# Two transformer layers on one core: the stages' unread TensorE products taken out, layer 1 in a renewed order, layer 0's fills first

## The chip, the core and the metric

The kernel runs on one core of a Trainium2 chip. The core's engines work side by side, each through its own queue in order: TensorE (PE) multiplies, VectorE (DVE), ScalarE (ACT) and GpSimd (POOL) compute elementwise, SyncE (SP) issues the DMAs. They wait for each other by semaphores only. The metric is the device time of one execution in microseconds.

## The reference

Eight sequences of 512 tokens with 256 channels go through four sublayers, each `x = layernorm(x + f(x))`:

```python
x = L0_attn_x                                  # (8, 512, 256)
x = layernorm(x + L0_attn(x))                  # 16 heads of 16, rotary, causal softmax
x = layernorm(x + L0_ffn(x))                   # top-1 of 8 experts per token, exact gelu
x = layernorm(x + L1_attn(x))                  # window of 128, plus 64 pooled latents, gated
x = layernorm(x + L1_ffn(x))                   # one expert of 8 per sequence, relu
```

In layer 0 a head's scores are `q k^T / 4` under a causal mask; each token is sent to the expert whose gate is largest. In layer 1 every token sees the 128 tokens up to itself, and a second attention over 64 pooled tokens is mixed in by a gate; the sequence's mean picks its expert.

## The kernel before, in words

The program has three stages one behind the other, with a barrier between: `layer0_attention` (0 to about 556 us of the profile), `experts` (to 718) and `layer1`. The two attention stages go through eight batches (b, one sequence each) with software pipelining. Their order is written as numbers: `schedule0` and `schedule1` give each item of each batch a time, in units of one group of four heads, sort the items, and every engine walks the same sorted list and does its own part of it. `SHIFTED` and `MOVED` add a small amount to the time of a kind of item, `front0` (with `AHEAD0`) and `front1` replace the times of the first items. So a number in these tables moves an item in every engine's queue.

Per batch of an attention stage: `turn_x`/`x_in` transpose the rows (layer 1; in layer 0 `xt` loads them transposed), `qk` projects, `rope` and `sum` rotate (layer 0), `hi`, `rest`, `mid` and `lo` split q and k into three bf16 parts, `park` writes the parts to DRAM, and `stack` reads them back as stacked operands of 96 rows. For each of four head groups `max` makes score tiles on TensorE and their row maxima on VectorE (11 units a group in layer 0, 5 in layer 1), `split` cuts the maxima into bf16 parts, `turn`/`turned` transpose them, `send` puts them into rows 96 to 98 of the stacked q, `exp` makes the transposed scores again and ScalarE's exponentials of them, and `values` multiplies by v. `ones` fills rows 96 to 127 of the stacks, once per stack, before the first `send` or `exp`. Then `turn_o`/`norm`, in layer 1 the latent branch (`rkv`, `rq`, `bd`, `rvr`, `ls`, `lt`, `r`), `gate` and `mix`, then `turn_a`, `out`, `add`, the layer norm, and in layer 1 the expert: `turn_z`, `rl`, `choose`, `near`, `h`, `up`, `fin`. In layer 0 `logit`, `pick`, `rank` and `scatter` send each row to a list in DRAM that is sorted by expert; `experts` works 39 tiles of 128 rows from it, and layer 1 gathers its rows from the experts' output.

What the change and the steps touch: `keep_busy` (L97) issues `count` products of the bf16 identity with a broadcast mask into a bank that nobody reads; it is called at nine places, 172 products in all. SyncE's first load in layer 0 is the whole of `w_qkv` (L329), then xT, and with the second batch's xT the rope table, constants and small weights (L333 to L337). VectorE's stream in layer 0 begins with a wait for the rope table, ahead of its loop (L616); its `ones` are L626 and L627. TensorE's `claim` waits until the reader of the bank's last use is done: layer 0 has two such banks and three for maxima, layer 1 three and two.

Of the kernel before, what the change touches and what calls it, by code (L numbers as in the profile page):

```python
# [94 lines left out]

def keep_busy(pe, m, bank, count):  # L97

    for _ in range(count):  # L100
        pe.matmul(bank[:, :], m["idb"][:, :], spread(m["mT0"][:, :], P, NT), start=True, stop=True)
# [80 lines left out]
def schedule0():  # L182
# [78 lines left out]
def layer0_attention(nc, m, g, a, w, ew, xs_dram, park, flat):  # L261
# [18 lines left out]
    with ExitStack() as ctx:  # L280
# [21 lines left out]
        lp = Loop(nc, ctx, ["w_in", "rope_in", "const_in", "wg_in", "wo_in", "half_set", "consts", "sqs", "roots", "normed", "root_set", "setup_steps", "xt0", "xt1", "v_set", "k_set", "q_set", "zero_set", "cleared", "held", "one_hot", "rank_ps", "scored", "exp_l", "counted", "placed", "listed", "qk_ps", "roped", "summed", "hi", "rest", "mid", "lo",  # L302
# [23 lines left out]
        with nc.Block(no_gpsimd_drain=True) as block:  # L326
            @block.sync
            def _(sp):
                sp.dma_start(w["qkv0"][:, :, :], a["qkv0"].rearrange("(c p) n -> p c n", p=P)).then_inc(lp["w_in"], 16)  # L329
                for kind, b, i, j in seq:  # L330
                    if kind == "xt":
                        if b == 1:
                            sp.dma_start(w["rope"][:, :, :], a["rope"]).then_inc(lp["rope_in"], 16)  # L333
# [59 lines left out]
            def _(pe):  # L393
# [6 lines left out]
                for kind, b, i, j in seq:  # L400
                    q, k = QS[b % 2], KS[b % 2]
                    if kind == "qk":
                        if i == 0 and j == 0:
# [113 lines left out]
                    elif kind == "turn_x":  # L517
                        if b == B - 1 and i == 0:
                            pe.wait_ge(lp["s_max"], NMAX * NG * B)
                            keep_busy(pe, m, mx[1], 10)  # L520
# [16 lines left out]
                    elif kind == "rank":  # L537
# [304 lines left out]
def experts(nc, m, g, a, w, late, xs_dram, ys_dram):  # L842

    NX, NY = 12, 4
    with ExitStack() as ctx:
# [12 lines left out]
        with nc.Block(no_gpsimd_drain=True) as block:  # L858
# [18 lines left out]
            def _(pe):  # L877
# [32 lines left out]
                keep_busy(pe, m, ps[1], 6)  # L910
# [8 lines left out]
                keep_busy(pe, m, ps[1], 24)  # L919
# [80 lines left out]

def front1():
# [14 lines left out]
    for c in range(KC):  # L1016
        time["turn_x", 1, c, 0], time["x_in", 1, c, 0] = -5.2 + 0.1 * c, -5.1 + 0.1 * c
    return time
# [115 lines left out]
def layer1(nc, m, g, ys_dram, park, out_dram):  # L1134
# [20 lines left out]
    with ExitStack() as ctx:  # L1155
# [57 lines left out]
        with nc.Block(no_gpsimd_drain=True) as block:  # L1213
# [35 lines left out]
            def _(pe):  # L1249
# [8 lines left out]
                for kind, b, i, j in seq:  # L1258
# [715 lines left out]
```

## Time and profile before

| what | us |
|---|---|
| median of 3 runs (lowest, highest) | 1327.37 (1327.31, 1329.86) |
| profiled execution | 1328.57 |
| its span, first to last instruction | 1326.8 |
| TensorE busy | 1163.5 (88%) |
| VectorE busy | 927.4 (70%) |
| ScalarE busy | 605.6 (46%) |
| GpSimd busy | 276.5 (21%) |
| granted TensorE clock, mean | 0.956 |

A row of the timeline gives start and duration in us, the engine, the line of the kernel, the operation with output and input, how many instructions are merged, and in brackets how long the engine had been idle and what ended that. PEld is the load of a weight, which overlaps.
### The profile page before, as it was taken

The page shows a single profiled execution, that of the slowest core. Times are in us where ns is not written, and L with a number is a line of the kernel's source. Part 1 is how long each engine was busy: PE and PEld are TensorE (multiplying, and loading weights), DVE is VectorE, ACT ScalarE, POOL GpSimd, SP SyncE. Part 2 cuts the span into 40 slices and gives each one's busy share as a digit, 9 for nine tenths or more (in the row PEclk, how much of TensorE's full clock was granted, in tenths as well). Part 3 has the DMA queues.
Part 4 walks back from the last instruction along what each step waited for, and adds up shares of the span by engine and source line. Part 5 has one row for each costly group of instructions (what it writes and reads, how often), then busy time and mean ns, then how long its engine had stood idle before and what let it go on. Part 6 is the DMA issues. An engine that isn't in the chain of part 4 may idle for free. (4 is left out here: it accounts for less than half of the span.)

```text
span 1326.8 us, 32573 instructions
## 1 busy us (share of the span) xinstructions
PE 1163.5 (88%) x12513; PEld 762.4 (57%) x12513; DVE 927.4 (70%) x2335; ACT 605.6 (46%) x1144; POOL 276.5 (21%) x294
## 2 busy tenths in 40 slices
PE   5399799999999998699998789898989898989875
PEld 3145466565655664399995355556565656555542
DVE  4798487877888783367777577777777677777643
ACT  1046255555556565155552135454546354635431
POOL 3201121212212011111113221032323232303113
PEclk8699899999999999799999989999999999999888
DMA  5443534435152435252211633505151515140000
GB/s 185 111 123 96 142 90 105 133 89 153 57 136 70 109 102 192 75 196 73 72 50 48 175 89 103 122 26 153 35 144 42 138 35 145 42 109 19 3 17 16
DMA packets 68264, 126.81 MB, mean 96 GB/s; under 512 B 8320, under 2 KB 58128, under 8 KB 64784
## 3 DMA queue, kind: packets, MB, share of 16 engines
q1 hardware_dynamic: 65040, 116.33, 31.7%
q0 software_dynamic: 3072, 8.41, 2.0%
q8 instruction: 101, 1.65, 0.5%
q14 instruction: 51, 0.42, 0.1%
HBM read 83.27 MB, written 40.66 MB: 93 GB/s over the span
## 5 line engine op out<-in xcount | busy, mean ns | idle before, releaser
L589 ACT ACTIVATE arena<-pair 128x512 f32<-128x512 f32 x320 | 185.2, 597 | 140.0 <-PE pair L463 134.6
L1531 ACT ACTIVATE second_probs<-pair 128x512 f32<-128x512 f32 (+1 forms) x256 | 135.6, 541 | 200.2 <-PE pair L1393 162.2
L669 DVE TENSOR_REDUCE first_maxima<-bank 128x1 f32<-128x512 f32 (+3 forms) x235 | 145.2, 634 | 20.8 <-PE bank L434 20.0
L1691 DVE TENSOR_REDUCE second_maxima<-bank 128x3 f32<-128x480 f32 (+1 forms) x160 | 105.2, 660 | 61.0 <-PE bank L1360 58.9
L456 PE MATMUL pair<-stacks 128*128 128x512 bf16 (+3 forms) x512 | 122.5, 301 | 19.9 <-DMA stacks<-first_m_turned 13.3
L431 PE MATMUL bank<-stacks 96*128 96x512 bf16 (+3 forms) x343 | 88.1, 310 | 22.2 <-DVE first_maxima L669 16.0
L1385 PE MATMUL pair<-second_q_stack,second_k_stack 128*32 128x160 bf16 (+4 forms) x2048 | 84.0, 231 | 4.0 <-ACT second_probs L1531 2.8
L669 DVE TENSOR_REDUCE first_maxima<-pair 128x1 f32<-128x512 f32 (+3 forms) x117 | 74.4, 636 | 18.3 <-PE pair L434 17.8
L463 PE MATMUL pair<-constants_bf 128*128 128x256 bf16 (+1 forms) x320 | 80.5, 251 | 0.0
L895 PEld LDWEIGHTS pair<-expert_xsT,expert_W_near 128*128 128x128 f32 x624 | 77.1, 195 | 4.7 <-ACT expert_xsT L938 2.9
L895 PE MATMUL pair<-expert_xsT,expert_W_near 128*128 128x128 f32 x624 | 78.1, 279 | 1.6 <-ACT expert_xsT L938 1.6
L927 ACT ACTIVATE expert_W_near<-stacks 128x1024 f32 x39 | 41.1, 1057 | 79.0 <-PE pair L895 63.5
L480 PE MATMUL pair<-arena,first_values 128*32 128x512 f32 (+3 forms) x1024 | 76.4, 439 | 0.7 <-ACT arena L589 0.7
L456 PEld LDWEIGHTS pair<-stacks 128*128 128x128 bf16 x512 | 43.9, 97 | 57.2 <-ACT arena L589 16.0
L814 POOL TENSOR_TENSOR first_halves<-first_halves 128x512 f32<-128x512 f32 x32 | 40.7, 1272 | 164.0 <-DVE first_halves L654 163.9
L906 PE MATMUL pair<-stacks,expert_hT 128*128 x312 | 73.9, 380 | 0.6 <-ACT expert_hT L942 0.6
L1385 PEld LDWEIGHTS pair<-second_q_stack,second_k_stack 128*32 128x32 bf16 x2048 | 42.5, 96 | 55.5 <-issue 45.2
L410 PE MATMUL bank<-first_xT,w_qkv 128*128 128x512 f32 x128 | 59.9, 611 | 9.6 <-DMA first_xT<-in_xT 6.8
L654 DVE TENSOR_TENSOR first_halves<-bank,rope 128x512 f32<-128x512 f32 x64 | 42.1, 686 | 37.1 <-PE bank L410 37.0
L1408 PE MATMUL pair<-second_probs,second_values 128*32 128x256 f32 (+1 forms) x1024 | 60.4, 356 | 3.0 <-ACT second_probs L1531 2.8
L906 PEld LDWEIGHTS pair<-stacks,expert_hT 128*128 128x128 f32 x312 | 56.2, 190 | 7.0 <-issue 1.0
L434 PE MATMUL bank<-constants_bf 128*128 128x128 bf16 (+2 forms) x235 | 59.0, 251 | 0.0
(344 smaller groups left out, 2565.4 us busy)
## 6 DMA issues: line engine op xcount, KB each, us to landing
stacks<-parked SPq DMA_DIRECT2D x96, 256.0 KB, 5.2
parked<-first_parts SPq DMA_DIRECT2D x32, 384.0 KB, 2.8
second_q_stack<-parked SPq DMA_DIRECT2D x48, 256.0 KB, 5.3
second_k_stack<-parked SPq DMA_DIRECT2D x48, 256.0 KB, 8.3
parked<-second_parts SPq DMA_DIRECT2D x30, 384.0 KB, 2.5
expert_xs<-sorted_x SPq DMA_DIRECT2D x39, 128.5 KB, 2.1
sorted_y<-expert_ys SPq DMA_DIRECT2D x39, 128.0 KB, 1.7
first_xT<-in_xT SPq DMA_DIRECT2D x8, 512.0 KB, 4.2
```

What stands on the lines that cost most here:

```text
L431: pe.matmul(mx[n % 3][:, x * wide:(x + 1) * wide], q[0:ROWS, i * GH + hh, qt * P:(qt + 1) * P], k[0:ROWS, i * GH + hh, 0:wide], start=(x = ...
L456: pe.matmul(ex[n % 2][:, lo:lo + wide], k[:, i * GH + hh, kt * P:(kt + 1) * P], q[:, i * GH + hh, kt * P:S], start=(lo == 0), stop=True, s ...
L463: ins = pe.matmul(o, m["idb"][:, :], spread(m["mT0"][:, :], P, len(heads) * len(tiles)), start=False, stop=True, skip_group_check=True)
L480: ins = pe.matmul(pv[VW * hh:VW * (hh + 1), kt * P:S], V[b % 2][:, kt, i * GH + hh, :], PT[:, slot(b, i, hh), lo:lo + S - kt * P], start=( ...
L589: act.activation(PT[:, s:s + len(heads), lo:lo + each], ex[n % 2][:, 0:len(heads) * each].rearrange("p (h q) -> p h q", h=len(heads)), ACT ...
L669: dve.tensor_reduce(nm[:, i, qt, heads[0]:heads[0] + len(heads)], mx[n % 3][:, 0:wide].rearrange("p (h k) -> p h k", h=len(heads)), AX.X, ...
L895: last = pe.matmul(pair[0][:, (j % 2) * F + n * P:(j % 2) * F + (n + 1) * P], near[:, j % 2, c, n * P:(n + 1) * P], xsT[:, j % 2, c * P:(c ...
L906: last = pe.matmul(pair[1][:, (j % 2) * F:(j % 2) * F + D], hT[:, j % 2, c, :], W2[:, c, bass.ts(e, D)], start=(c == 0), stop=(c == FC - 1))
L1385: pe.matmul(ex[n % 2][s * SUB:(s + 1) * SUB, lo:lo + wide], k[:, h, k0:k0 + SUB], q[:, h, k0:k0 + wide], start=(y == 0), stop=True, skip_g ...
L1408: ins = pe.matmul(pv[VW * hh:VW * (hh + 1), q0:q1], V[:, kt, i * GH + hh, :], PT[:, slot(b, i, hh), lo:lo + q1 - q0], start=(kt == 0), sto ...
L1531: act.activation(PT[:, s:s + len(heads), lo:lo + each], scores[:, :, 0:each], ACT.Exp, scale=SCALE).then_inc(lp["exps"], 1)
L1691: dve.tensor_reduce(nm[:, i, :, :].rearrange("p t h -> p (t h)")[:, first:end], mx[n % 2][:, 0:(end - first) * wide].rearrange("p (u k) -> ...
```

## The change

It does three things.

- **Unread products.** `keep_busy` and all its calls are removed, and with them two waits of TensorE for the last batch's maxima that stood ahead of calls.
- **Layer 0's fills first.** `ones` of the first stacks gets the time -9.9 in place of -3.1 and so becomes VectorE's first item. The wait for the rope table moves from the head of VectorE's stream to the first `rope`. The load of `w_qkv` is cut in two: the 256 columns of q first, the 512 of k and v ahead of the rope table, with a semaphore of its own (`wkv_in`) for which TensorE waits at batch 0's third `qk`.
- **Layer 1's order.** `MOVED` has new numbers, and a new table `AHEAD1` shifts six items of the front. The largest: `max` 0.397 earlier in every group, `bd` 1.463 in place of 0.092 earlier, `qk` 2 0.609 earlier, `park` 1 0.138 in place of 0.056 earlier. In sorted lists: TensorE and VectorE have two more `max` units of the next group ahead of each `split`; TensorE has `r(b,0)` and one more `max` ahead of `turn_a`, and `turn_o(b,1)` ahead of `turn_x`; in the front SyncE has `park(1,3)` ahead of `send(0,0)`, and VectorE has `ones(0,0)` ahead of `lo(1,1)`. No item is added or dropped, and GpSimd's order is the same.

```diff
-def keep_busy(pe, m, bank, count):
-    for _ in range(count):
-        pe.matmul(bank[:, :], m["idb"][:, :], spread(m["mT0"][:, :], P, NT), start=True, stop=True)
...
-                       (-0.55, "fold"), (-0.5, "fold_in"), (-3.1, "ones")):
+                       (-0.55, "fold"), (-0.5, "fold_in"), (-9.9, "ones")):
...
-                sp.dma_start(w["qkv0"][:, :, :], a["qkv0"].rearrange("(c p) n -> p c n", p=P)).then_inc(lp["w_in"], 16)
+                per_chunk = a["qkv0"].rearrange("(c p) n -> p c n", p=P)
+                sp.dma_start(w["qkv0"][:, :, 0:D], per_chunk[:, :, 0:D]).then_inc(lp["w_in"], 16)
                 for kind, b, i, j in seq:
                     if kind == "xt":
                         if b == 1:
+                            sp.dma_start(w["qkv0"][:, :, D:3 * D], per_chunk[:, :, D:3 * D]).then_inc(lp["wkv_in"], 16)
                             sp.dma_start(w["rope"][:, :, :], a["rope"]).then_inc(lp["rope_in"], 16)
...
                     if kind == "qk":
+                        if b == 0 and i == 2:
+                            pe.wait_ge(lp["wkv_in"], 16)
...
                     elif kind == "turn_x":
-                        if b == B - 1 and i == 0:
-                            pe.wait_ge(lp["s_max"], NMAX * NG * B)
-                            keep_busy(pe, m, mx[1], 10)
...
-                            keep_busy(pe, m, mx[1], 32)
...
-                dve.wait_ge(lp["rope_in"], 16)
                 for kind, b, i, j in seq:
...
                         of = i ^ j
+                        if k == 0 and j == 0:
+                            dve.wait_ge(lp["rope_in"], 16)
                         dve.wait_ge(lp["qk_ps"], 4 * b + of + 1)
...
-                keep_busy(pe, m, ps[1], 6)
                 turn_in(0)
...
-                keep_busy(pe, m, ps[1], 24)
...
+AHEAD1 = {
+    ("hi", 0, 2, 0): -0.102, ("qk", 1, 2, 0): -0.294, ("rest", 0, 0, 0): 0.328, ("rest", 0, 1, 0): -0.029,
+    ("rest", 1, 3, 0): -0.048, ("v", 0, 0, 0): -0.292,
+}
...
-    "bd": {None: -0.092}, "choose": {None: -0.007}, "g_exp": {None: 0.08}, "gather": {None: -0.036}, "h_in": {None: -0.033},
...
-    "ones": {None: -0.093}, "out": {0: 0.066}, "park": {1: -0.056}, "qk": {1: 0.001},
...
+    "bd": {None: -1.463}, "choose": {None: -0.114}, "fin": {0: -0.088}, "g_exp": {None: 0.08}, "gather": {None: -0.036},
...
+    "lt_in": {0: 0.031, 1: 0.146}, "max": {None: -0.397}, "mix": {1: -0.049}, "near": {None: 0.003}, "new": {None: -0.049},
+    "new2": {None: 0.019}, "new_x": {0: -0.073, 2: -0.056}, "norm": {1: -0.001, 2: 0.079}, "ones": {None: -0.211},
+    "out": {0: 0.066}, "park": {1: -0.138}, "qk": {0: -0.048, 1: -0.047, 2: -0.609, 3: -0.048},
+    "r": {0: -0.19, 1: 0.073, 2: 0.073, 3: 0.073}, "r_in": {0: 0.017, 1: 0.017, 2: 0.11, 3: 0.108},
...
                 pe.wait_ge(m["late_in"], 16)
-                keep_busy(pe, m, mx[1], 24)
...
-                        if b == 0 and i == 2:
-                            keep_busy(pe, m, mx[1], 28)
                         bank = claim("v", b, i)
...
                     elif kind == "turn_a":
-                        if b == B - 1 and i == 0:
-                            pe.wait_ge(lp["s_max"], NMAX * NG * B)
-                            keep_busy(pe, m, mx[1], 22)
...
                     elif kind == "turn_z":
-                        if b == B - 1 and i == 0:
-                            keep_busy(pe, m, mx[1], 16)
...
                     elif kind == "h":
-                        if b == B - 1:
-                            keep_busy(pe, m, mx[1], 10)
```

## Rows read from the trace of the kernel before

**Rows 1.** the page's busy tenths of TensorE and its granted clock in 40 slices

```profile
PE   5399799999999998699998789898989898989875
...
PEclk8699899999999999799999989999999999999888
```

**Rows 2.** stage windows: busy us and instructions of each engine, clock, DMA share, GB/s

```profile
50.00:60.00 10.00, 1.68 (x6) 0.39 (x6) 8.43 (x9) 0.00 (x0) 0.62 (x1) 0.50 0.17 41
...
965.00:1030.00 65.00, 59.88 (x958) 38.19 (x958) 48.48 (x131) 32.82 (x69) 17.21 (x16) 1.00 0.34 92
```

**Rows 3.** timeline, layer 0's front: start us, us, engine, line, operation, [idle before]

```profile
6.84 5.09 PE L410 MATMUL bank<-first_xT,w_qkv 128*128 128x512 f32 x8 [6.84 <-DMA first_xT<-in_xT]
...
10.32 0.69 DVE L654 TENSOR_TENSOR first_halves<-bank,rope 128x512 f32<-128x512 f32 x1 [9.45 <-PE bank L410]
...
11.96 1.89 DVE L654 TENSOR_TENSOR first_halves<-bank,rope 128x512 f32<-128x512 f32 x3 [0.95 <-PE bank L410]
...
45.12 1.74 DVE L662 TENSOR_TENSOR first_parts<-first_halves,first_parts 128x512 bf16<-128x512 f32 x1
...
47.76 3.47 DVE L626 MEMSET stacks<- 32x4096 int32 x1 [0.91 <-issue]
...
52.04 3.47 DVE L627 MEMSET stacks<- 32x4096 int32 x1 [0.80 <-issue]
...
58.33 0.61 PE L431 MATMUL bank<-stacks 96*128 96x512 bf16 x1 [14.35 <-DVE first_maxima L669]
```

**Rows 4.** DMA issues of the first 75 us: count, KB each, us to landing

```profile
w_qkv<-in_qkv SPq DMA_DIRECT2D x1, 768.0 KB, 4.4
...
first_xT<-in_xT SPq DMA_DIRECT2D x3, 512.0 KB, 5.4
```

**Rows 5.** timeline of TensorE: the first work behind unread products

```profile
536.24 1.97 PE L524 MATMUL bank<-constants,first_x 128*128 128x128 f32 x8 [3.24 <-DVE first_x L715]
...
557.92 2.72 PE L101 MATMUL bank<-constants_bf 128*128 128x512 bf16 x6 [6.70 <-PEq L61]
...
725.98 1.52 PE L1265 MATMUL bank<-constants,second_x 128*128 128x128 f32 x8 [2.41 <-DMA second_x<-sorted_y,place_dense]
...
763.62 3.62 PE L1332 MATMUL bank<-arena,second_xT 128*128 128x272 f32 x8 [4.92 <-DVE second_rests L1643]
```

**Rows 6.** windows of half or full clock at the seams

```profile
536.20:542.00 5.80, 5.07 (x22) 4.67 (x23) 0.00 (x0) 1.19 (x2) 0.00 (x0) 0.50 0.00 0
...
560.60:565.90 5.30, 4.80 (x21) 4.10 (x20) 0.14 (x1) 0.69 (x3) 0.00 (x0) 0.50 0.45 124
...
726.30:733.00 6.70, 5.92 (x14) 2.97 (x12) 5.06 (x14) 1.88 (x3) 4.38 (x6) 0.51 0.26 78
...
784.30:791.10 6.80, 6.10 (x119) 4.63 (x116) 5.69 (x10) 4.88 (x10) 1.70 (x1) 0.52 0.20 57
...
1291.20:1296.40 5.20, 5.20 (x12) 3.95 (x13) 0.99 (x2) 0.00 (x0) 0.00 (x0) 0.50 0.00 0
...
1303.20:1304.30 1.10, 1.08 (x8) 0.85 (x8) 0.00 (x0) 0.41 (x1) 1.06 (x1) 1.00 0.00 0
...
1311.00:1316.60 5.60, 4.01 (x13) 1.90 (x12) 0.83 (x2) 0.68 (x1) 0.00 (x0) 1.00 0.00 0
```

**Rows 7.** timeline of TensorE: four f32 instructions of 512 columns at either clock

```profile
728.28 3.75 PE L1281 MATMUL pair<-second_xT,arena 128*128 128x512 f32 x4 [0.78 <-ACT second_xT L1485]
...
1311.09 1.93 PE L1462 MATMUL bank<-second_turned,second_down_near 128*64 128x512 f32 x4
```

**Rows 8.** TensorE's waits from 840 to 1225 us: in total, times, longest

```profile
PE bank L1426 <- DVE second_normed L1737: 5.8, 5, 2.1
...
PE bank L1469 <- issue: 3.9, 8, 0.9
...
PE bank L1265 <- DMA second_x<-sorted_y,place_dense: 1.7, 2, 1.0
```

**Rows 9.** timeline of TensorE, first batch of layer 1

```profile
784.06 0.39 PE L1367 MATMUL bank<-constants_bf,second_m_parts 128*12 128x128 bf16 x4 [2.17 <-DVE second_m_parts L1705]
```

More of the change, by code:

```diff
@@ L301, in layer0_attention @@
         ends, past, late = [sb(f"ends{i}", [P, E]) for i in range(2)], sb("past", [P, MT, E]), sb("late_f", [P, MT])
-        lp = Loop(nc, ctx, ["w_in", "rope_in", "const_in", "wg_in", "wo_in", "half_set", "consts", "sqs", "roots", "normed", "root_set", "setup_steps", "xt0", "xt1", "v_set", "k_set", "q_set", "zero_set", "cleared", "held", "one_hot", "rank_ps", "scored", "exp_l", "counted", "placed", "listed", "qk_ps", "roped", "summed", "hi", "rest", "mid", "lo",
+        lp = Loop(nc, ctx, ["w_in", "wkv_in", "rope_in", "const_in", "wg_in", "wo_in", "half_set", "consts", "sqs", "roots", "normed", "root_set", "setup_steps", "xt0", "xt1", "v_set", "k_set", "q_set", "zero_set", "cleared", "held", "one_hot", "rank_ps", "scored", "exp_l", "counted", "placed", "listed", "qk_ps", "roped", "summed", "hi", "rest", "mid", "lo",
                             "park0", "park1", "stack0", "stack1", "v_ps", "s_ps", "s_max", "split", "m_ps", "m_dma0", "m_dma1",
@@ L1017, in front1 @@
         time["turn_x", 1, c, 0], time["x_in", 1, c, 0] = -5.2 + 0.1 * c, -5.1 + 0.1 * c
+    for item, late in AHEAD1.items():
+        time[item] += late
     return time
 MOVED = {
-    "bd": {None: -0.092}, "choose": {None: -0.007}, "g_exp": {None: 0.08}, "gather": {None: -0.036}, "h_in": {None: -0.033},
-    "hi": {0: -0.055, 1: -0.055, 2: -0.055, 3: -0.021}, "l_exp": {None: -0.111},
-    "lo": {0: -0.043, 1: 0.214, 2: -0.043, 3: -0.043}, "ls": {0: 0.035, 1: -0.035}, "lsub": {1: -0.099}, "lt_in": {1: 0.146},
@@ L1025 @@
-    "near": {None: 0.003}, "new2": {None: 0.019}, "new_x": {0: -0.073, 2: -0.056}, "norm": {1: -0.001, 2: 0.079},
-    "ones": {None: -0.093}, "out": {0: 0.066}, "park": {1: -0.056}, "qk": {1: 0.001},
-    "r": {0: -0.059, 1: -0.059, 2: -0.059, 3: -0.059}, "r_in": {0: -0.007, 1: -0.007, 2: -0.007, 3: 0.034},
-    "rest": {1: -0.043, 2: -0.094}, "rkv": {None: 0.143}, "rkv_in": {None: 0.125}, "rq": {None: -0.406}, "rq_in": {None: 0.089},
-    "rvr_in": {1: 0.09}, "stack": {1: 0.531}, "turn_a": {0: 0.024}, "turn_o": {0: 0.067, 1: -0.016, 2: 0.067, 3: 0.067},
@@ L1030 @@
-    "turn_x": {1: 0.074}, "turn_z": {0: -0.033, 1: -0.076}, "up": {0: -0.041, 1: 0.017}, "v": {2: 0.01, 3: 0.015},
-    "v_in": {0: 0.031, 1: 0.031, 2: 0.031}, "values": {0: -0.029}, "z_in": {0: -0.069, 1: -0.069},
+    "bd": {None: -1.463}, "choose": {None: -0.114}, "fin": {0: -0.088}, "g_exp": {None: 0.08}, "gather": {None: -0.036},
+    "h_in": {None: -0.033}, "hi": {0: -0.079, 1: -0.079, 2: -0.079, 3: -0.045}, "l_exp": {None: -0.111}, "l_p": {None: -0.013},
+    "l_sum": {1: -0.122}, "lo": {0: -0.036, 1: -0.047, 2: -0.036, 3: -0.036}, "ls": {0: 0.035, 1: -0.035}, "lsub": {1: -0.099},
@@ new lines @@
+    "lt_in": {0: 0.031, 1: 0.146}, "max": {None: -0.397}, "mix": {1: -0.049}, "near": {None: 0.003}, "new": {None: -0.049},
+    "new2": {None: 0.019}, "new_x": {0: -0.073, 2: -0.056}, "norm": {1: -0.001, 2: 0.079}, "ones": {None: -0.211},
+    "out": {0: 0.066}, "park": {1: -0.138}, "qk": {0: -0.048, 1: -0.047, 2: -0.609, 3: -0.048},
+    "r": {0: -0.19, 1: 0.073, 2: 0.073, 3: 0.073}, "r_in": {0: 0.017, 1: 0.017, 2: 0.11, 3: 0.108},
+    "rest": {1: -0.043, 2: -0.094}, "rkv": {None: 0.143}, "rkv_in": {None: 0.125}, "rq": {None: -0.406}, "rq_in": {None: -0.122},
@@ L1032 @@
+    "rvr": {0: -0.037}, "rvr_in": {1: 0.09}, "send": {None: 0.272}, "stack": {0: 0.164, 1: 0.941}, "turn_a": {0: 0.082, 1: 0.023},
+    "turn_o": {0: 0.018, 1: -0.065, 2: 0.018, 3: 0.018}, "turn_x": {1: 0.074}, "turn_z": {0: -0.032, 1: -0.076},
+    "up": {0: -0.041, 1: 0.017}, "v": {0: -0.018, 1: -0.018, 2: -0.008, 3: -0.003}, "v_in": {0: 0.086, 1: 0.031, 2: 0.031},
+    "values": {0: -0.069, 1: -0.034}, "z_in": {0: -0.069, 1: -0.069},
 }
```

## The prediction

> **What bounds the kernel now.** I read the page's slices first [rows 1]: TensorE is busy at nine tenths almost everywhere. A slice is 33 us. Low are the first two, the fifth (one wait for a DMA in layer 0, which the change leaves), the one from 531 us, the one from 730 us and the last two, and around these the granted clock sags as well. So TensorE is the bound in the batches, and a chain of waits is the bound at the four seams: the front of layer 0, the front of the experts, the front of layer 1 and its end. Next I took the stage windows [rows 2]: between 50 and 60 us TensorE works 1.68 of 10 us while VectorE works 8.43, and in a settled batch of layer 1 (965 to 1030 us) TensorE works 59.88 of 65 us and VectorE 48.48. The first window is a front held up by VectorE. The second leaves 5.1 us a batch to win at most. Then I read the timeline of each seam and the list of waits of layer 1's settled part.
>
> **Layer 0's memsets first.** In the old order VectorE has finished a `lo` at 46.86 us (45.12 + 1.74), then fills the tails of the first q and k stacks, and only at 55.51 us (52.04 + 3.47) goes on to the remainder that its order puts before the maxima [rows 3]. The two fills are 3.47 us each and have 0.91 and 0.80 us ahead of them, so they take 8.65 us. TensorE has done three score tiles by then, has no free bank, and stands 14.35 us until the first maximum. In the new order the fills are the first item of VectorE's loop. VectorE's first product starts at 10.32 us; before that it has one small fill. 0.9 + 8.65 is about 9.5 us, so the fills end just before they are in the way. Nothing else is queued at 46.86: the input of the remainder has only to be rounded by ScalarE, which I let cost 0.15 of the 8.65. **-8.5 us**. If the cover at the front were missing by 1 us, VectorE would pass on 1 us and no more, since the fills need no data. The wait for the rope table moves behind them and to the first product. The table is loaded behind the same bytes as before.
>
> The projection weights are now loaded as 256 KB of q columns, then xT, then the other 512 KB. The 768 KB load took 4.4 us from issue to landing and the 512 KB of xT behind it 5.4 us [rows 4]; TensorE starts at 6.84 us on xT's landing. With 512 KB less in front, q and xT together are the size of the old weight load alone, so they should land about when it did: 0.74 + 4.4 = 5.1 us, some 1.7 us earlier. The third projection waits for the later columns; they land with the bytes that xT had behind it before, while TensorE is on the second. VectorE went on at 11.96 us as TensorE's second projection ended (6.84 + 5.09), so now it could go on by 10.3, after a first product of 0.69 us that can start at 9.5: nearly all of the gain passes. **-1.5 us**, with 0 and 1.7 as its ends. The whole front: **-10.0 us**, between -7.5 and -10.5. What is late next is the stacks' DMA and VectorE's maxima; all of them hang on this chain, no load has a fixed hour, so the gain travels to the end.
>
> **The unread products.** There are 172 of them, 128x512 each, in nine places: 10 and 32 at the end of layer 0, 6 and 24 around the experts, 24 and 28 in layer 1's front, 22, 16 and 10 at its end. First, none of them delays work by more than a trifle. The ten at 530.68 us end 3.24 us before their successor's input comes; the six ahead of the experts end at 560.64 (557.92 + 2.72), as the first tile lands; the layer-1 front's end 2.41 us before its first rows land; the 28 inside that front end 4.92 us early [rows 5]. The same holds for the others, but the last ten end as the hidden product starts at 1311.09, with no wait between [rows 7]; I allow 0.2 us to be won there.
>
> Second, their clock. Behind the groups at 530, 557, 718 and 1281 us the clock was at half (1.2 GHz) all the same: 5.07 us of work at 0.50 after 536.2, 4.80 after 560.6, 5.92 at 0.51 after 726.3, 5.20 after 1291.2 [rows 6], and the group inside layer 1's front is a fifth of the kind. Taking those groups out costs only the little that ran at full speed before each fall; I estimate 0.2 us at each front of layer 1 and 0.5 ahead of 1291.2, 0.9 in all. The others differ. After the sixteen that follow the last `out` TensorE was at 1.00 (2.4 GHz) when it turned the normed rows at 1303.2, 1.08 us of work; and after the last ten it was at 1.00 for the hidden and the up products, 4.01 us of work between 1311 and 1316.6 [rows 6]. Without them I expect half speed there. The transposes then cost up to 1.08 us more, of which ScalarE's reading of the first half hides one half (+0.5). The hidden product's four instructions move 512 columns each, as the four that took 3.75 us at half in layer 1's front; it took 1.93 [rows 7], so +1.8. The up product is the rest, 2.08 us, in two halves; VectorE is still on the first when the second is done, so I take half of the first's doubling, +0.5. Sum: 0.9 + 0.5 + 1.8 + 0.5 - 0.2 = **+3.5 us**, between 0.5 (the clock comes up by itself after the first microseconds) and 6.0 (0.9 and all of 1.08 and 4.01 doubled).
>
> The Trainium skill speaks against this part. Its page "TensorE: Matmul & The Clock Gate", section "Part 1: The HAM clock gate", says that the gated rate is the default and that only sustained activity releases it. By that rule every group ought to have helped to hold the clock; the trace agrees at the last two places and shows 0.50 behind the other five. What it would make of the time is rival 3.
>
> **Layer 1's renewed order.** The maxima of a group move 0.4 group ahead (`max` -0.397), so two more units of each group stand before its `split`; in the settled part I followed what now stands ahead of each wait. The transposes of the mixed rows (L1426) waited 5.8 us for VectorE's mix [rows 8], counting one of the two kinds of bank that they write; before them TensorE now has a remote product and one more unit of maxima, about 1.2 us, while VectorE has as many maxima as before ahead of its mix. I take 6 over both kinds. The turn of the next rows (L1265) waited 1.7 us for the gathered rows, counted likewise; four more transposes of `turn_o` now stand ahead, I take 2. The waits before the up product (L1469, 3.9 us, for an index to be read) and before `qk` (L1281) keep their neighbours; I take nothing. **-8 us** over the batches. Below: 0, if the waits only move; above: 20, three of the 5.1 us a batch [rows 2] in some seven batches.
>
> In the first batch TensorE stood 2.17 us for a split at 784.06 [rows 9] and then ran 6.10 us of work at 0.52 [rows 6]. In the new order there is more work ahead of that turn, which could save up to 5 (2.17 and half of 6.10). Against it, SyncE now issues `park(1,3)` before the first `send`; it waits for VectorE's `lo(1,3)`, and the first group's exponentials wait for that send, perhaps as long as TensorE stood there before, beside two more units of maxima that now precede them. I take **-1.5**, between +2 and -5. The fills of layer 1's stacks move ahead of `lo(1,1)`; they hide in the stretch that ends with the 4.92 us wait [rows 5], as they did before.
>
> **The sum.** -10.0 + 3.5 - 8 - 1.5 = -16.0 us. The profiled execution took 1328.57 us (span 1326.8), 1.2 above the median of the runs shown, so 1312.6 on its scale and about 1311 on the median's, 1327.4.
>
> **Rivals.** (1) The order brings nothing: TensorE's waits in a batch move to other lines. For it speaks that these waits are short and lie at many lines. 1327.4 - 10.0 + 3.5 = 1321. (2) It brings most of what is there: 20 instead of 8, and the first batch's 5: 1311 - 15.5 = about 1296. Against it: VectorE and ScalarE keep their chains. (3) The products carry the clock in most executions, and the profiled one was an unlucky sample: behind the three shortest gaps (536, 726, 1289) that is half of 5.07 + 5.92 + 5.20, 8.1 us to be lost: 1319. The timed runs shown (1327.31 to 1329.86) lie at most 1.3 us below the profiled one, which speaks against it. This is what the skill's rule on the clock gate would give. (4) Slower: the maxima now fall on VectorE where it does the products of a mix, and TensorE, with two banks for maxima, waits for them once a batch as long as it did for a split at 784.06, 2.17 us [rows 9], with nothing gained elsewhere: 1327.4 - 10.0 + 3.5 + 7 x 2.17 = 1336. It decides for slower from (10.0 - 3.5 + 2.65) / 7 = 1.3 us a batch, net. Against it: VectorE is busy 48.48 of 65 us [rows 2], and one unit of maxima stands between. (5) The change does not do what it says at the front, because the rope table or the second projection holds VectorE anyway; then only the fills' part is won, 1312.5, inside the forecast.
>
> **How the numbers follow.** Forecast (1306 to 1317) 0.50; rival 1 (1317 to 1324) 0.27; rival 2 (under 1306) 0.13; rival 3 0.05; rival 4 0.05. The range 1300 to 1322 leaves out the far half of rival 2, rival 4 and edges. A measurement of this kernel can tell about 0.2%, 2.65 us: faster than 1324.7 has 0.93, within it 0.04, slower 0.03.
>
> **What would show it.** Right: VectorE's first two large instructions are the fills, from 0.9 to 9.5 us; the first maximum comes near 47.5 us in place of 57.59, and the experts' first product 10 us earlier than 560.66; behind the removed groups the clock is at 0.50 as before, and at the end the hidden product takes near 3.7 us; between 840 and 1225 us L1426 and L1265 wait under 3 us in all. Wrong: the first maximum comes but the 10 us are lost again before 500 us; a new wait for `second_maxima` of over 1 us a batch; or half-speed stretches inside the batches that were not there.

## The result, and the profile after

The changed kernel took 1319.94 us (median of 9, 1317.99 to 1325.93) against 1326.84 us (median of 9, 1322.96 to 1329.86): ratio 0.9951, 95% interval 0.9936 to 0.9965. That is faster by 6.5 us of 1327. The forecast was 1311; the time lies in the range of 1300 to 1322, between rival 3 (1319) and rival 1 (1321), and does not tell these two apart by itself. The profiled execution of the changed kernel is the shortest of its nine (1317.99, span 1316.2), that of before (1328.57) is longer than eight of its nine timed ones, so the two spans differ by 10.6 us, more than the medians do (6.9).

The slices of the changed kernel's page [rows 1 for before]:

```profile
PE   6597999999999996399995589998989898989853
...
PEclk9599899999999999599997889999999999999976
```

The first two slices hold 6 and 5 tenths instead of 5 and 3. The low slices at the experts' front, at layer 1's front and at the end are still there, and the last two are lower.

Timeline of the changed kernel, layer 0's front (start us, us, engine, line, operation; [rows 3]):

```profile
1.78 3.47 DVE L618 MEMSET stacks<- 32x4096 int32 x1 [0.91 <-issue]
...
5.23 5.80 PE L407 MATMUL bank<-first_xT,w_qkv 128*128 128x512 f32 x8 [5.23 <-DMA first_xT<-in_xT]
6.06 3.47 DVE L619 MEMSET stacks<- 32x4096 int32 x1 [0.80 <-issue]
...
9.56 0.69 DVE L648 TENSOR_TENSOR first_halves<-bank,rope 128x512 f32<-128x512 f32 x1
11.07 1.89 DVE L648 TENSOR_TENSOR first_halves<-bank,rope 128x512 f32<-128x512 f32 x3 [0.82 <-PE bank L407]
...
49.37 0.61 PE L428 MATMUL bank<-stacks 96*128 96x512 bf16 x1 [5.58 <-DVE first_maxima L663]
```

The fills lie in front, as forecast, and TensorE goes on at 49.37 us instead of 58.33: 8.96 us. Its wait there fell from 14.35 to 5.58.

TensorE's timeline at the other seams of the changed kernel [rows 5, 7]:

```profile
552.30 0.66 PE L879 MATMUL bank<-constants,expert_xs 128*128 128x128 f32 x2 [16.66 <-DMA expert_xs<-sorted_x]
...
722.12 3.75 PE L1282 MATMUL pair<-second_xT,arena 128*128 128x512 f32 x4 [0.78 <-ACT second_xT L1477]
...
1290.58 1.11 PE L1441 MATMUL bank<-constants,second_normed 128*128 128x128 f32 x4 [5.26 <-ACT second_normed L1541]
1291.48 1.06 PE L1441 MATMUL pair<-constants,second_normed 128*128 128x128 f32 x4
...
1298.82 3.67 PE L1454 MATMUL bank<-second_turned,second_down_near 128*64 128x512 f32 x4 [3.14 <-ACT second_down_near L1557]
1304.01 1.13 PE L1461 MATMUL pair<-arena,second_h_downT 128*128 x4 [1.52 <-ACT second_h_downT L1563]
1304.97 1.04 PE L1461 MATMUL bank<-arena,second_h_downT 128*128 x4
```

Windows at the seams of the changed kernel (us, busy and instructions of PE, PEld, DVE, ACT, POOL, clock, DMA share, GB/s; [rows 6]):

```profile
553.00:562.50 9.50, 7.98 (x35) 7.58 (x36) 0.69 (x1) 3.62 (x5) 0.00 (x0) 0.50 0.44 120
720.00:726.30 6.30, 5.52 (x12) 2.80 (x11) 4.62 (x13) 1.58 (x3) 4.11 (x5) 0.50 0.28 83
...
1290.50:1292.60 2.10, 1.97 (x8) 1.57 (x8) 0.00 (x0) 0.90 (x4) 1.97 (x2) 0.50 0.00 0
1298.80:1306.10 7.30, 5.67 (x12) 2.10 (x12) 0.90 (x2) 0.68 (x1) 0.00 (x0) 0.70 0.00 0
```

The experts come up 8.4 us earlier than before (552.30 against 560.66), layer 1 6.2 us earlier (722.12 against 728.28). At the end the transposes ran at 0.50, and the hidden product took 3.67 us (1.93 before); the 0.70 of the last row is the mean over it and the up product.

TensorE's waits in six settled batches of the changed kernel (from the first mix at 845.1 us to the seventh at 1228.1; in total, times, longest; [rows 8]):

```profile
PE bank L1355 <- DMA second_k_stack<-parked: 4.8, 5, 2.8
PE bank L1416 <- DVE second_attended L1705: 2.6, 3, 0.9
PE bank L1331 <- DVE second_rests L1635: 2.4, 4, 0.6
PE bank L1282 <- ACT second_latentT L1507: 2.4, 2, 1.2
PE pair L1282 <- ACT second_latentT L1507: 2.3, 2, 1.2
...
PE pair L1266 <- DMA second_x<-sorted_y,place_dense: 0.6, 2, 0.4
...
PE bank L1422 <- DVE second_normed L1729: 0.5, 1, 0.5
PE bank L1266 <- DMA second_x<-sorted_y,place_dense: 0.5, 2, 0.4
```

The mix waits (old L1426, 5.8) are down to 0.5. In their place, at the head of the list, stands a wait that the old order did not have at all: scores for the maxima that wait for their k stack to land.

### The profile page after: what moved, and what is told of

It reads as the page before. It is cut to its first block and busy times, and to the rows that moved or that the text cites. A ratio compares the mean times of both kernels' runs of the same rounds, so it can differ in the third digit from the quotient of the medians.

```text
span 1316.2 us, 32232 instructions
## 1 busy us (share of the span) xinstructions
PE 1128.6 (86%) x12341; PEld 744.7 (57%) x12341; DVE 933.3 (71%) x2335; ACT 605.5 (46%) x1144; POOL 276.1 (21%) x294
## 5 line engine op out<-in xcount | busy, mean ns | idle before, releaser
L1384 PE MATMUL pair<-second_q_stack,second_k_stack 128*32 128x160 bf16 (+4 forms) x2048 | 80.3, 228 | 4.5 <-ACT second_probs L1523 4.5
L1384 PEld LDWEIGHTS pair<-second_q_stack,second_k_stack 128*32 128x32 bf16 x2048 | 39.2, 95 | 61.4 <-issue 48.7
```

The costliest lines, as they stand in the source:

```text
L1384: pe.matmul(ex[n % 2][s * SUB:(s + 1) * SUB, lo:lo + wide], k[:, h, k0:k0 + SUB], q[:, h, k0:k0 + wide], start=(y == 0), stop=True, skip_g ...
```

## The experiments

Ratios are to the kernel before, timed beside each run; a per mille is 1.3 us. "Products" are the unread ones. From each trace I also take four stretches: layer 1's front (first `second_xT` of ScalarE to its first `second_probs<-pair`), six batches (first to seventh mix, by the start of VectorE's `second_normed<-second_attended,second_gate_sum`), the last batch (seventh to eighth mix) and the end (from the eighth mix). All in us:

| run | order, products | ratio (95%) | front | six batches | last | end |
|---|---|---|---|---|---|---|
| before | old, kept | 1 | 57.7 | 387.2 | 49.8 | 40.5 |
| front alone | old, kept | 0.9931 (0.9910 to 0.9952) | 57.9 | 386.9 | 49.5 | 40.4 |
| products out alone | old, out | 1.0031 (1.0012 to 1.0050) | 57.0 | 385.9 | 47.1 | 43.9 |
| old order, no products | old, out | 0.9957 (0.9941 to 0.9973) | 59.0 | 385.6 | 45.6 | 44.0 |
| order alone | new, kept | 1.0013 (0.9991 to 1.0036) | 59.6 | 387.1 | 45.9 | 40.5 |
| products kept | new, kept | 0.9933 (0.9912 to 0.9954) | 59.7 | 390.7 | 46.1 | 40.4 |
| the change | new, out | 0.9951 (0.9936 to 0.9965) | 59.2 | 383.1 | 46.1 | 42.0 |

**The parts apart.** Four kernels, made of the diff's own hunks. Layer 0's part alone:

```diff
-                       (-0.55, "fold"), (-0.5, "fold_in"), (-3.1, "ones")):
+                       (-0.55, "fold"), (-0.5, "fold_in"), (-9.9, "ones")):
...
+                            sp.dma_start(w["qkv0"][:, :, D:3 * D], per_chunk[:, :, D:3 * D]).then_inc(lp["wkv_in"], 16)
```

> The kernel before with layer 0's part alone: memsets first, rope wait moved, weight load split. The prediction: -10.0, so 1317. By the trace of the changed kernel, whose experts come up 8.9 us earlier: 1318. Theory C (the gain is lost again at the products, whose groups end on the clock of something else): above 1321.

Measured 0.9931: -9.2 us. The front does nearly what the prediction gave it. The same without the split load (`w_qkv` in one piece):

> The kernel before with layer 0's memsets first and the rope wait moved, but the projection weights in one load of 768 KB as before. The prediction: -8.5 of the front's -10.0, so 1.5 us above the run of the front alone. By the trace of the changed kernel VectorE's early start is eaten again at the first score (42.02 against 42.22 us), and the split load is worth 0.2 to 0.5: the run of the front alone plus 0.5 at most (ratio near 0.9935).

Measured 0.9947 (0.9931 to 0.9962): the memsets bring 7.0 us, which leaves 2.1 for the split load. The two intervals overlap, so its share is not clear of noise; in the two traces the experts' first transposed tile (ScalarE's first `expert_xsT`) comes 1.8 us apart, at 551.75 and 553.58. The order alone (the new `MOVED` and `AHEAD1` in the kernel before):

```diff
+    for item, late in AHEAD1.items():
+        time[item] += late
...
+    "l_sum": {1: -0.122}, ... "max": {None: -0.397}, ... "send": {None: 0.272}, "stack": {0: 0.164, 1: 0.941}, ...
```

> The kernel before with layer 1's renewed order alone (the new offsets and the correction of its front). The prediction: -9.5, so 1317. Theory A: the first batch loses 2.4 us (as between 747 and 849 us in the trace of the changed kernel) and six settled batches gain 4.1, so with the last batch's few -3 to -5: 1322 to 1324. Theory B: the order brings all it was given, 1317 to 1319.

Measured 1.0013 (0.9991 to 1.0036): between -1.2 and +4.8 us, where -9.5 was forecast and even theory A expected -3. The removal alone, with the nine `keep_busy` calls taken out:

> The kernel before without the 172 unread products and the two waits that stood ahead of them, nothing else changed. The prediction and theory A: +3.5, so 1330. Theory B: +7 or more, 1334 and up, with half-speed stretches at the experts' front that are longer than the 10.3 us of before.

Measured 1.0031, +4.1 us (1.6 to 6.6): the forecast +3.5 holds. The two other pairs of the same hunks, front and order with the products, and front and removal with the old order:

> The changed kernel with all 172 unread products back in their nine places: front and renewed order without the removal. The kernel before at 1326.8, the changed one at 1319.9 (medians). Theory A (the removal costs the 3.5 us that the prediction gave it, and what is missing is missing in layer 1's order): 1316 to 1317. Theory B (the removal costs about twice that, because the clock comes up later behind the missing groups in most executions): 1311 to 1313. By the prediction's own sum it would be 1307.

> The changed kernel with layer 1's order as before: layer 0's front and the removal alone. By the prediction's order step (-9.5) this is 9.5 slower than the changed kernel: 1329. If the order brings nothing, as with the products kept: 1319 to 1321, the front's -9.1 and the removal's +4.1 against 1326.8 giving 1321.8.

Measured 0.9933 and 0.9957. So the renewed order was worth +0.0013, +0.0002 (0.9933 against 0.9931) and -0.0006 (0.9951 against 0.9957) in three settings, each known to about 0.003: nothing that can be measured, whether the products are there or not, and in none of them the forecast -9.5 us (-0.0072).

**Where the order's gain goes.** Windows over the six batches, the kernel before and then the order alone:

```profile
849.30:1236.50 387.20, 353.15 (x5756) 226.39 (x5748) 284.22 (x778) 195.07 (x409) 100.65 (x90) 0.99 0.31 82
```

```profile
852.60:1239.80 387.20, 357.73 (x5764) 226.53 (x5752) 289.18 (x778) 195.29 (x409) 101.88 (x90) 0.99 0.31 82
```

TensorE's idle time did fall, from 34.0 us (387.20 - 353.15) to 29.5. But its busy time rose by 4.6 us at the same clock, for eight instructions more of 5756, and the six batches take 387.2 us in both. So it is in the two other pairs: behind the new front, with the products, the idle time fell from 33.7 to 30.4 us and the busy time rose from 353.2 to 360.2; without the products 33.0 fell to 26.8, and 352.6 rose to 356.3. Why the same products fill more of TensorE's time in the new order, no run shows. VectorE's busy time rose by 5.0 us too. That, at least, has a place in the trace. The chain that ended last in the changed kernel runs over the k stack's landing in six places, one of them like this (start us, us, what):

```profile
964.45 2.13 DVE second_parts L1639
971.40 1.53 SPq L1240
975.50 0.76 SPq L1240
976.93 8.31 DMA second_k_stack<-parked
985.76 1.92 PE bank L1430 x8
```

From VectorE's `lo` over `park` and the stacks' loads to the k stack, for which TensorE waits. This `lo` took 2.1 us, where the median is 0.70. Timeline of the changed kernel around it:

```profile
964.10 1.91 POOL L1815 TENSOR_TENSOR second_latent<-second_latent,second_latent_rec 128x1024 f32<-128x1024 f32 x1
964.45 2.12 DVE L1639 TENSOR_TENSOR second_parts<-second_rests,second_parts 128x512 bf16<-128x512 f32 x1
```

GpSimd's `l_p` began 0.35 us ahead of it, and `lo` ended 0.56 us behind `l_p`'s end. `l_sum` (VectorE) adds up the latent branch's exponentials, and `l_p` (GpSimd) scales them by it. The new order has `l_sum(b,1)` ahead of the last two `v_in`, a maximum and `lo(b+1,3)`; in the old order it came behind `lo`, and `l_p` with it. The Trainium skill, page "SBUF — State Buffer", section "Who interferes with whom", says that a VectorE instruction with two inputs in SBUF shares a read port with GpSimd's reads, and that whichever comes second waits for the whole of the first; the 2.12 us agree: 1.56 until the end of `l_p` and 0.56 behind it. Three attempts to take this chain apart, all with layer 0's new front and the products kept. SyncE's queue in its old order, the rest renewed (against 0.9933):

```diff
-"park": {1: -0.138} ... "send": {None: 0.272}, "stack": {0: 0.164, 1: 0.941},
+"park": {1: -0.056} ... "stack": {1: 0.531},
```

> Front, unread products and renewed order as in the run with the products kept (1317), but SyncE's queue in its old order: each park again behind its send, each stack's loads again where they were (offsets of park, send and stack as before); the other engines keep the renewed order. Theory D (the renewed order does take TensorE's old waits away, and SyncE's later stacks and sends give them back: 4.8 to 5.9 us of waits for the k stack in six batches, some 2 us in the first batch): 1310 to 1312, no wait for second_k_stack. Theory E (TensorE, VectorE and ScalarE hold each other within a batch, so that the waits go to other lines whatever SyncE does): 1316 to 1318.

Measured 0.9921 (0.9902 to 0.9940); k stack waits 2.7 us in one place, six batches 387.2 us. The opposite, SyncE's new order alone on the front alone (against 0.9931):

> The front alone (1316.4) with SyncE's queue alone in the renewed order (the new offsets of park, send and stack); TensorE, VectorE, ScalarE and GpSimd keep their old order. Theory D: SyncE's order is what costs: its first send is 5 us later and TensorE waits for k stacks, 1319 to 1322. Theory E: with the maxima at their old places there is slack for the stacks; only the first batch loses up to 2: 1316 to 1318.5.

Measured 0.9955 (0.9938 to 0.9971), 3.2 us slower than the front alone, though the two intervals overlap; layer 1's front took 59.2 us, six batches 390.1. The maxima at their old places:

```diff
-"max": {None: -0.397},
```

> As the run with the products kept (1317), but the maxima at their old places (no offset of max) in the orders of TensorE and VectorE; all else of the renewed order stays, SyncE's queue too. Theory D: the maxima no longer come before their stacks have landed, so the waits for second_k_stack (5.7 us in six batches there) go, while the mix waits (L1426, 5.8 us before) come back: 1315 to 1318. Theory E: the same time as with them, 1316 to 1318, with waits at yet other lines. If it is under 1313, the earlier maxima were the harm by themselves.

Measured 0.9925 (0.9901 to 0.9949); no wait for k stacks is left, the mix wait that theory D has come back is at 0.5 us, six batches took 385.1 us, and other lines wait. Theory E (a wait taken away comes back elsewhere) stands in this run and in that with SyncE's old queue. Then `l_sum` and `l_p` at their old offsets, so that they no longer meet `lo`; first with SyncE's new queue, then with its old one:

```diff
-"l_p": {None: -0.013}, "l_sum": {1: -0.122},
```

> As the run with the products kept (front, products, renewed order: 1317), but l_sum and l_p at their old offsets, so that GpSimd's l_p no longer starts beside VectorE's lo(b,3). There that lo takes 2.1 us in each batch and 0.69 elsewhere, and the chain of the changed kernel runs from it over park and the k stack's landing to the next group's scores. Theory F (this collision is what gives the order's gain back): lo at 0.69, k stack waits under 2 us in six batches instead of 5.7, 1309 to 1312. Theory E (whatever wait is taken away, another takes its place): lo at 0.69, but 1316 to 1318.

> Both at once: SyncE's queue in its old order and l_sum and l_p at their old offsets; TensorE keeps the renewed order. Theories D and F: no k stack waits at all, and with the mix waits gone as well 1307 to 1311. Theory E: 1316 to 1318, six settled batches in 387 us as in every run so far.

Measured 0.9892 (0.9876 to 0.9909) and 0.9939 (0.9920 to 0.9957). The first looks like theory F, the second speaks against it. So the same edit on the changed kernel itself:

> The changed kernel as it is (1319.9), without unread products, with l_sum and l_p alone at their old offsets. Theory F (the collision of GpSimd's l_p with lo(b,3) takes the renewed order's gain back in every batch): the same 4 to 6 us less as between the two runs with the products kept (ratios 0.9933 and 0.9892): 1314 to 1316, six settled batches no longer with k stack waits of 4.8 us. Rival (that difference came from the clock's chance in two runs): 1319 to 1321.

Measured 0.9954 (0.9933 to 0.9974): as without the edit (0.9951). The rows of VectorE's `lo` in the six batches (ns: shortest, median, longest) of the changed kernel and of this one:

```profile
L1639 DVE TENSOR_TENSOR second_parts<-second_rests,second_parts x20: 681/703/2293, 849.8 to 1159.0; 128x512 bf16<-128x512 f32 x20
```

```profile
L1639 DVE TENSOR_TENSOR second_parts<-second_rests,second_parts x20: 679/688/1047, 847.5 to 1157.7; 128x512 bf16<-128x512 f32 x20
```

The collision is gone, k stack waits fell from 4.8 to 2.3 us, and the time is the same. So the collision is real and not what holds the batches of the changed kernel; why it seemed worth 5 us in one pair and nothing in another is not settled.

**Is it TensorE's own work?** Five unread products more ahead of the hidden product of six batches, in the old order and in the renewed one:

```diff
                        bank = claim("h", b, 0)
+                        if b < 6:
+                            keep_busy(pe, m, bank, 5)
```

> The front alone (old order of layer 1, ratio 0.9931) with five more unread products of 128x512 in front of the hidden product of each of the first six batches, into the bank that it has just claimed: 0.226 us each by the group of sixteen that takes 3.62 us, 1.1 us a batch, 6.8 in all. Theory T (TensorE's own work paces the settled batches; its waits are only where its work happens to be interrupted): +5 to +7, ratio 0.997 to 0.998. Theory E (the engines pace one another and TensorE has 34 us of idle time in six batches to take this up): under +2, ratio below 0.9946.

> The same five products a batch in the renewed order (products kept, ratio 0.9933). Theory T: +5 to +7, ratio 0.997 to 0.9985. Theory E: under +2, ratio below 0.995. If the old order takes them up and the renewed one does not, then the renewed order has less slack left at TensorE.

Measured 0.9981 (0.9967 to 0.9995) and 0.9973 (0.9957 to 0.9989): +6.6 and +5.3 us for 6.8 us of work, each known to about 3.5. Theory T, though in the renewed order the interval just reaches theory E's 2 us. In the loaded old order's trace nothing of it went into the idle time, which is 33.3 us (392.10 - 358.85), where the front alone has 33.7. The window and the first waits of the loaded old order:

```profile
838.70:1230.80 392.10, 358.85 (x5786) 227.79 (x5778) 283.98 (x778) 195.08 (x409) 100.61 (x90) 1.00 0.31 80
```

```profile
PE bank L1431 <- DVE second_normed L1744: 5.8, 5, 2.1
...
PE bank L1270 <- DMA second_x<-sorted_y,place_dense: 3.6, 3, 1.9
PE pair L1413 <- ACT second_probs L1538: 2.3, 2, 1.2
PE bank L1286 <- ACT second_latentT L1522: 2.1, 3, 0.9
```

The wait for the mix is again 5.8 us in five places, as without the load. A wait whose length does not change when TensorE gets more work ahead of it behaves as one that hangs on TensorE's own earlier product. The load stood at one place of the batch, behind the wait for the expert's weights (`near`); other places were not tried.

**Layer 1's front and its last batch.** SyncE's queue in the first batch, the kernel before and then the order alone:

```profile
775.32 1.98 SPq L1229 DMA_DIRECT2D second_q_stack<-second_m_turned  x3
777.35 0.44 SPq L1223 DMA_DIRECT2D parked<-second_parts  x1
```

```profile
757.05 23.38 SPq L1233 DMA_DIRECT2D parked<-second_parts  x4
780.52 10.73 SPq L1239 DMA_DIRECT2D second_q_stack<-second_m_turned  x6
```

The first `send` is 5.2 us later, behind the fourth `park`; the first rows came 0.9 us later in that run, so 4.3 are the order's. ScalarE's timeline of the same stretch, before and then the order alone:

```profile
774.71 0.59 ACT L1520 ACTIVATE second_m_turned<-bank 12x512 bf16<-12x512 bf16 x1
...
782.23 1.28 ACT L1510 ACT_TABLE_LOAD   x1 [5.17 <-DVE second_latent L1663]
783.52 1.06 ACT L1510 ACTIVATE second_latent<-second_latent 128x1024 f32<-128x1024 f32 x1
784.48 1.07 ACT L1531 ACTIVATE second_probs<-pair 128x512 f32<-128x512 f32 x2
```

```profile
777.49 0.59 ACT L1530 ACTIVATE second_m_turned<-bank 12x512 bf16<-12x512 bf16 x1
...
785.04 1.28 ACT L1520 ACT_TABLE_LOAD   x1 [5.16 <-DVE second_latent L1673]
786.34 1.06 ACT L1520 ACTIVATE second_latent<-second_latent 128x1024 f32<-128x1024 f32 x1
787.30 1.06 ACT L1541 ACTIVATE second_probs<-pair 128x512 f32<-128x512 f32 x2
```

ScalarE's first exponentials of the scores (`second_probs`) stand behind those of the latent branch (L1510, L1520, with a table load of 1.28 us), for whose input from VectorE ScalarE waits 5.2 us in both orders. In all twenty traces they begin 9.1 to 9.2 us after the end of the first `turned`, whether the `send` follows that at once (0.03 us, as before) or 2.4 us later behind `park(1,3)`. So the late `send` is not what they wait for; the front is longer by as much as `turned` is later: it ended 48.5 us after ScalarE's first `second_xT` before and 50.3 in the order alone. What makes `turned` late stays open: with SyncE's old queue it ended at 52.6 and 49.9 us (without the collision) and the front took 61.8 and 59.1, with the maxima at their old places at 50.1, and with SyncE's new queue alone at 50.0.

Two kernels take the new order from a later time on only. With the renewed offsets let in over one group, from time 26 and from time 2 (there without the collision):

```diff
+        time += old + (new - old) * min(1, max(0, time - LAST_FROM))
```

> The front and the unread products (1316.4), the old order in the first six batches of layer 1, and the renewed offsets let in only from the seventh batch's last groups on (over one group, from time 26). If the renewed order's gain in the last batch (49.5 to 46 us from the seventh to the eighth mix in three runs) is its own and its loss in the layer's front (57.9 to 59.7) is avoided: 1312 to 1314. If the gain there is the clock's chance: 1316 to 1317.

> Front and unread products kept, the old order through layer 1's front and the renewed one, l_sum and l_p at their old offsets, let in over one group from time 2 on (in the first batch). Theory (the renewed order's front costs 2 us by SyncE's park ahead of the first send, and its batches gain once the collision is gone): from the first rows' turn to the first exponential 58 us as in the old order instead of 59.8, and 2 us less than the run without the collision: ratio near 0.9877, 1310. Rival (what the front loses is won back behind it, as the batches wait for one another): ratio 0.989, the same.

Measured 0.9888 (0.9871 to 0.9905) and 0.9897 (0.9876 to 0.9918). The first, 1311.3 us, has the lowest median of all and is faster than both kernels: front, products, old order, and the new one in the last batch alone. The intervals of the second and of the renewed order without the collision (0.9892) overlap with its own. In the second the front is back at 58.0 us, but it is no faster than with the new front (0.9892). The last batch took 44.7 to 47.4 us wherever the order was new; in the old order with the products it took 49.4 to 49.8 in four traces, but 47.3 in the loaded one and 45.6 and 47.1 in the two without products. The granted clock of that batch goes with this: 0.86 to 0.90 in the four, 0.96 in the loaded one, 1.00 and 0.96 in the two without products, and 0.93 to 1.00 wherever the order was new. At 0.96 the old order took 47.3 us (loaded) and 47.1 (products out) and the new one 45.4 (the second of these two kernels); at 1.00 the old took 45.6 and the new 44.7 (SyncE's old queue). So by single traces one to two us of the gain are the order's, and the rest goes with the clock.

**The products' place.** Only those at layer 1's end, or only those around the experts, put back into the changed kernel (0.9951):

> The changed kernel with only the 22, 16 and 10 unread products of layer 1's end back (1319.9 without). The prediction put 3.1 of the removal's 3.5 us there: 1317, with 40.4 us from the last mix to the end as before (42.0 without) and the hidden product back at 1.93 us. If the cost lies at the experts' front instead (+2.2 in the one trace): 1319 to 1320.

> The changed kernel (1319.9) with only the 6 and 24 unread products around the experts' front back. If the removal's cost lies there (the trace of the changed kernel lost 2.2 us between 550 and 570 us, at half clock until 562.5): 1317 to 1318. If those 2.2 us are the clock's chance, since kernels with the products took 137.1, 138.8 and 140.4 us for the experts as well: 1319 to 1320.5.

Measured 0.9946 (0.9922 to 0.9969) and 0.9979 (0.9960 to 0.9998). Neither gives the 4 us back; with those around the experts it came out 3.7 us slower than without, above what either side had expected, and the two intervals barely overlap. The end took 38.4 to 40.5 us in the traces that have all products, 41.6 with those of the end alone and 42.0 to 44.3 without, so the cost shows there; the timed run with the end's products back does not confirm it. The experts' stage (ScalarE's first `expert_xsT` to its last `expert_W_near`) took 137.0 to 140.4 us in kernels with all the products and 138.5 to 140.5 without those around it, so the 2.2 us that the changed kernel's trace lost between the experts' front and layer 1 (8.4 and 6.2 us ahead) lie within what kernels with the same products differ by.

## Why the prediction missed

**Layer 0's memsets and the split load** (-8.5 and -1.5): right in sum, -9.2 us (0.9931), with -7.0 and -2.1. VectorE's first maximum came at 48.62 us, where I had said 47.5, and the experts 8.4 us earlier instead of 10. The split's -2.1 is not clear of noise, and its way was not quite as I told it. xT landed 1.6 us earlier (5.23 against 6.84), but TensorE's first two projections took 5.80 us instead of 5.09, so VectorE's second product began only 0.9 us earlier (11.07, where I had said 10.3). The first score, behind the stacks' landing, came 0.2 us earlier than before (42.02 against 42.22), in the trace of the front alone 1.1 us (41.12).

**The unread products** (+3.5): right in size, +4.1 (1.6 to 6.6) alone, and +3.5 and +2.4 by the two pairs behind the new front (0.9957 against 0.9931, 0.9951 against 0.9933). Their steps: behind the removed groups the clock was at 0.50, the hidden product took 3.67 us (I took 3.75), the transposes were 1.97 us of work instead of 1.08. The up product, which I also put at half, ran at 1.13 and 1.04 us in the changed kernel; in the removal alone it was at 2.07 and 1.87. Rival 3, which had 8.1 us more lost than that, is outside the interval of the removal alone, and this tells it from rival 1.

**The renewed order, settled batches** (-8): this is the step that failed. I followed what stands ahead of each wait and took off the waits for which more work now stands in front: L1426 and L1265. The two that I had listed did go: in the changed kernel those for the mix and for the gathered rows are 0.5 and 1.1 us. With every releaser the two lines wait 3.6 us, above the 3 that I gave as the sign, as the transposes of the mixed rows wait 2.0 us for VectorE's remainders. What I did not ask is whether the path past them became shorter. It did not: in three settings the order, first batch included, was worth +1.7, +0.3 and -0.8 us instead of -9.5, and the six batches took 0.1 less, 3.8 more and 2.5 us less. A part of what the listed waits gave up came back at other lines, where TensorE waited for k stacks, for ScalarE's transposed latents and for VectorE's remainders. What TensorE's idle time still lost, 3 to 6 us in the six batches, stood against 4 to 7 us more of busy time, and the cause of that stays open. I had also called the neighbours of `qk` unchanged and priced its wait at nothing: for the latents it rose from 2.4 us (2.1 and 0.3) to 4.7 (2.4 and 2.3). And I did not price that the order moved SyncE's stacks later and the maxima that read them earlier.

**The first batch** (-1.5, between +2 and -5): the sign was wrong. In the traces layer 1's front is longer by 1.9 and 1.8 us (57.7 to 59.6, and 57.9 to 59.7), near the end of +2 that I gave, but not for the reason that I gave there: `park(1,3)` does hold the first `send` back by 2.4 us, and yet the first exponentials do not wait for it. They stand behind the latent branch on ScalarE, 9.2 us after the first `turned` in either order, and `turned` is what comes later. That the size fits is luck.

**The rivals.** Rival 1, the order brings nothing, 1321 us at 0.27, is what happened. Its reason, that TensorE's waits move to other lines, is right only in part, as idle time went too and busy time came in its place. I put -8 ahead of it because the listed waits seemed to be a reserve. Rival 2 did not come, and rival 3 is out by the removal alone. Rival 4 did not come: TensorE does not wait for `second_maxima` near 1.3 us a batch. Rival 5 differs from the forecast by the split load's share alone, which the timed runs do not resolve.

## What to carry to other kernels

Before a wait is counted as a gain, find what its releaser hangs on: if that is the waiting engine's own earlier product, filling the wait with later work may only empty another place. Idle time that is gone is not yet time won: here six batches had 3 to 6 us less of it, and the kernel was no faster. A cheap test is to add a known amount of work to that engine: if the time grows by all of it and the waits keep their lengths, they were no reserve for work at that place. And before a late DMA is blamed for a late start, look whether the start moves with the DMA or with something ahead of both.

## What the runs showed that I had not expected

An engine with 34 us of idle time in 387 took up almost nothing of 6.8 us of added work. A VectorE subtraction of two SBUF operands took 2.12 us, where the median is 0.70, beside one GpSimd multiplication of 1.91 us. And the executions of single kernels spread more than the 0.2% that I had taken as the limit of measurement: those of the kernel before from 1319.7 to 1331.6 us beside one set of runs, those of the renewed order with its maxima at their old places from 1310.3 to 1328.6. The granted clock of the six batches lay between 0.98 and 1.00 and that of the last batch between 0.86 and 1.00 from trace to trace. Differences under 3 us between two variants should not be read from one pair of runs.
